# Rows of five of the eight experts picked by one-hot matrices on TensorE, three gathered by GpSimd, instead of four and four

**Profiler page.** How to read it: one execution, slowest core, us unless ns; L and a number is a source line. 1 busy time by engine, 2 the same in 40 slices (tenths; PEclk the granted TensorE clock), 3 DMA queues, 4 the chain that set the end, 5 groups by cost and what they waited for, 6 DMA issues and landing times.

```text
span 202.5 us, 2944 instructions
## 1 busy us (share of the span) xinstructions
PE 152.6 (75%) x925; PEld 124.3 (61%) x925; DVE 123.9 (61%) x445; ACT 89.4 (44%) x225; POOL 86.1 (43%) x102
## 2 busy tenths in 40 slices
PE   0669797465129869899977879999999999299800
PEld 0336475341027547788865667999989999198700
DVE  3686777659799987378685887578545633341100
ACT  4343665548141156455344132355655865253300
POOL 1170843258043102014412000366878788752671
PEclk9999999969655999999999799999999999859985
DMA  4999900003300000001112000024454323130210
GB/s 118 303 325 351 378 19 2 0 0 104 104 0 3 0 3 0 0 26 29 34 45 81 0 0 0 1 26 117 62 145 48 96 25 32 21 32 0 25 12 0
DMA packets 13182, 13.00 MB, mean 64 GB/s; under 512 B 1956, under 2 KB 10800, under 8 KB 13040
## 3 DMA queue, kind: packets, MB, share of 16 engines
q1 hardware_dynamic: 9840, 11.21, 17.6%
q0 software_dynamic: 3328, 1.61, 7.1%
HBM read 10.82 MB, written 2.36 MB: 65 GB/s over the span
## 4 chain that ended last, share of the span: by engine, by line
PE 58%; DVE 19%; issue 7%; ACT 6%; DMA 4%; POOL 3%; SPq 0%; DVEq 0%; POOLq 0%; ACTq 0%
PE bank L1031 9%; PE bank L725 6%; PE bank L696 5%; PE bank L981 5%; PE bank L1004 4%; PE bank L702 4%; PE bank L1009 4%; PE bank L1005 4%; PE bank L927 4%; POOL out L474 3%; PE bank L749 3%; DVE h L1237 2%; PE bank L1015 1%; DMA room<-z_rows,idx_g 1%; DVE nmax_a L1140 1%
## 5 line engine op out<-in xcount | busy, mean ns | idle before, releaser
L474 POOL DMA_INDIRECT out<-x,idx_s x24 | 37.0, 1542 | 31.6 <-issue 20.7
L1514 DVE TENSOR_TENSOR room<-bank,probsT 128x320 f32<-128x320 f32 x32 | 15.6, 487 | 20.1 <-ACT probsT L673 19.8
L1004 PE MATMUL bank<-xhl,whl 128*128 128x320 f32 x64 | 21.4, 342 | 1.1 <-ACT xhl L647 0.7
L1005 PE MATMUL bank<-xhl,whl 128*128 128x320 f32 x64 | 19.9, 318 | 0.0
L1031 PE MATMUL bank<-w,room 128*128 128x128 f32 (+1 forms) x144 | 19.8, 288 | 0.0
L1031 PEld LDWEIGHTS bank<-w,room 128*128 128x128 f32 (+1 forms) x144 | 17.8, 181 | 1.8 <-issue 1.2
L673 ACT ACTIVATE probsT<-bank 128x320 f32<-128x320 f32 x32 | 14.0, 438 | 7.8 <-PE bank L1009 6.9
L661 ACT ACTIVATE x<-bank,ws 128x128 f32<-128x128 f32 (+1 forms) x24 | 7.2, 361 | 19.7 <-PE bank L1031 14.6
L1009 PE MATMUL bank<-xhl,whl 128*128 128x320 f32 x64 | 15.2, 321 | 0.2 <-DVE xhl L1502 0.2
L1004 PEld LDWEIGHTS bank<-xhl,whl 128*128 128x128 f32 x64 | 12.6, 196 | 2.5 <-DVE room L1514 1.0
L460 POOL DMA_INDIRECT room<-z_rows,idx_g x12 | 11.9, 993 | 3.7 <-issue 3.7
(11 more groups left out here) (242 smaller groups left out, 358.9 us busy)
## 6 DMA issues: line engine op xcount, KB each, us to landing
w<-w_T SPq DMA_DIRECT2D x8, 512.0 KB, 3.7
w<-w_T SPq DMA_DIRECT2D x8, 256.0 KB, 9.3
keysT<-ctx_T SPq DMA_DIRECT2D x1, 1024.0 KB, 5.6
keys<-ctx_keys SPq DMA_DIRECT2D x1, 768.0 KB, 6.6
out<-x_wt SPq DMA_DIRECT2D x4, 128.0 KB, 1.8
z_rows<-z_a SPq DMA_DIRECT2D x4, 128.0 KB, 1.8
x<-x SPq DMA_DIRECT2D x1, 384.0 KB, 4.2
out<-x,idx_s POOLq DMA_INDIRECT x24
```

Of the source, the lines that this page charges most:

```text
L474: pool.indirect_dma_start(out_rows, bass.IndirectOffsetOnAxis(ap=idx_s[0:m, c, e:e + 1], axis=0), ye[0:m, e % 2, c, :], None, bounds_check ...
L1004: pe.matmul(dst, whl[:, e % 2, 0, cols], xhl[:, e % 2, 0, :], start=True, stop=False)
L1005: pe.matmul(dst, whl[:, e % 2, 1, cols], xhl[:, e % 2, 0, :], start=False, stop=False)
L1514: dve.tensor_tensor(he[:, e % 2, c, :], bank[2 * (n % 2) + 1][:, 0:CAP], silu[:, n % 2, :], ALU.mult)\
```

**Timings so far.**

| what | value |
| --- | --- |
| time, median of 3 runs | 204.01 us (202.93 to 204.27) |
| the profiled execution: its own time, and its span | 204.29 us, 202.5 us |
| PE busy | 152.6 us (75%) |
| DVE busy | 123.9 us (61%) |
| ACT busy | 89.4 us (44%) |
| POOL busy | 86.1 us (43%) |
| granted TensorE clock, mean | 0.916 |
| L474, scatters, 24 of them | 37.0 us of POOL, 1542 ns each |
| L460, gathers, 12 of them | 11.9 us of POOL, 993 ns each |
| L981, matmuls of `dispatch`, 64 of them | 10.3 us of PE, 313 ns each |
| L1461, one-hots of `hot_e`, 32 of them | 10.3 us of DVE, 390 ns each |

**Computes.**

```python
probs = ex / (ex.sum(-1, keepdims=True) + 1e-12)
top_p, top_i = jax.lax.top_k(probs, K)             # K = 2 experts of 8 for each token
...                                                # rank: a token's place in its expert's queue
cap = max(1, math.ceil(math.ceil(T * K * CF) / E)) # 320 slots for each expert
kept = rank < cap
pos = jnp.where(kept, rank, cap)
buf = jnp.zeros((E, cap, D), x.dtype).at[e_s, pos].set(xn[t_s], mode='drop')
gu = jnp.einsum('ecd,efd->ecf', buf, W12)          # 128 -> 2 x 512
g, u = (gu[..., :D_FF], gu[..., D_FF:])
h = jax.nn.silu(g) * u
y = jnp.einsum('ecf,edf->ecd', h, W3)              # 512 -> 128
y_slot = y[e_s, jnp.minimum(pos, cap - 1)] * (w_s * kept.astype(x.dtype))[:, None]
out = jnp.zeros((T, D), x.dtype).at[t_s].add(y_slot)
```

**Patch.** The number of experts whose rows come by one-hot matrices goes from four to five, so expert 4 goes over from `turn_rows` to `dispatch`. Nine gathers are left, for experts 5, 6 and 7. The table of gathers issued behind the scatters of each expert goes from 4, 3, 2, 2, 1 to 4, 3, 1, 1. `hot_e` runs for experts 0 to 4, and the tile of gathered rows has room for three experts.

```diff
-ND = 4
+ND = 5
 XG = NE - ND
...
-            GATHERED = (0, 4, 7, 9, 11, 12, 12, 12, 12)
+            GATHERED = (0, 4, 7, 8, 9, 9, 9, 9, 9)
```

**Effect.** The kernel now needs 1.5% less time.

The first comparison gave 201.74 us median after the change (199.89 to 203.86, 4 runs) against 204.14 us before (202.93 to 207.03, 4 runs): ratio 0.9847, 95% interval 0.9801 to 0.9892. A second, on another occasion and with more runs, gave 200.52 us (199.85 to 202.92, 6 runs) against 204.31 us (23 runs): ratio 0.981, interval 0.9773 to 0.9846. The kernel became faster, by 1.5% and 1.9%. The forecast was 199.6 us; the first median lies 0.5 us above its range, the second inside it.

The account below looks back on a forecast made before the run. TensorE was taken to bound the expert loop; removing its gather wait and low clock, less 1.93 us of added matmuls, was to start expert 6's scatters 4.4 to 4.6 us earlier, giving 199.6 us, range 198.6 to 201.2.

Parts of the forecast that it names:

- The wait and the low clock: TensorE's 3.68 us stop for expert 7's last gather and the 0.75 granted clock after it; both were to go.
- The sixteen matmuls: Ahead of the second half of expert 3's up projection: 2.35 us replacing three transposes of 0.42, adding 1.93 us to TensorE's path.
- VectorE's eight additional one-hots: 2.64 us more VectorE work, said to fall into its idle 2.99 us before 150.81 and delay nothing.
- Expert 6's down projection: Said to end on TensorE at 179.9 instead of 184.56, 4.7 us earlier, at full clock.
- The scatters of experts 4 and 5: GpSimd's scatters after the change, said to be at 166.9 for expert 4 and 174.1 for expert 5.
- The scatters: Starts of successive experts' scatters at least about 7.0 us apart, putting expert 6's at 181.2 to 181.5.
- the sum: The loop's added-up times: expert 6's down projection 4.7 us earlier, its scatters, 1.3 behind before, giving 4.4 to 4.6 gained.
- The gain in the stretch: 4.4 to 4.6 us gained by the earlier start of expert 6's scatters.
- the rest behind expert 6's scatters: From the start of expert 6's scatters to the end of the kernel: said to be unchanged.

**Why the prediction was right about the loop and too hopeful about the total.**

**The main cause.** TensorE waited 3.68 us for the last gather, which GpSimd had issued at the end of a full queue, and behind the wait its granted clock was at half speed (0.50 from 176 to 182 us). The change takes three gathers out of that queue, so the last one lands in time; both the wait and the low clock disappear, and the stretch from expert 0's down projection to the end falls from 72.9 us to 68.5 and 68.7 in two traces. Two thirds of it is clock: with only the idle wait filled by dummy matmuls, and the gather as late as before, the stretch was 70.2 us, 2.7 shorter. With the sixteen matmuls added but all twelve gathers still issued, the wait was 1.75 us, the clock stayed at full, and the stretch was 70.0. The further 1.3 to 1.5 us down to 68.5 to 68.7 came when the three unread gathers went as well, and with them the rest of the wait and 1.1 us of delay for the scatters of expert 4.

**What was right.** The wait and the low clock were named and went. The sixteen matmuls took 2.35 us, as read; their net price on TensorE's path was 1.7 us (how much earlier it finished expert 6 in a kernel without them) against 1.93 expected, since the first matmul behind the three transposes is itself 0.2 us longer. VectorE's eight additional one-hots were expected to fit into 2.99 us of idle time; they took 2.59 and left 0.47. Expert 6's down projection was expected to end 50.3 us into the stretch and ended at 50.1 (180.42 + 3.16 - 133.48). The scatters of experts 4 and 5 were expected at 37.3 and 44.5 and came at 37.1 and 44.4.

**A term that was mis-sized.** The scatters, GpSimd's three DMAs for each expert that add its result to the output, were taken to start, from one expert to the next, at least 7.0 us apart, which came from one pair of rows and put expert 6's at 51.6 to 51.9. They came at 52.1 and 52.2, because expert 5's last scatter took 3.2 to 3.3 us from issue to landing where the row read before had 2.5. GpSimd restarts only when all earlier scatters have landed, so the spacing was 7.0 to 7.8 us. Expert 6's scatters began 2.0 us behind its down projection, where the sum had 1.3 from the trace before. The gain in the stretch was 4.2 to 4.4 instead of 4.4 to 4.6. For the landing, the Trainium skill (DMA: Bandwidth & Descriptors, "Anatomy of one DMA") puts most of a DMA's fixed cost of about 2.0 us down to the confirmation of the write; the 2.5 to 3.3 us seen here, of which about 1.4 to 1.7 is the issue on GpSimd, would be in line with a wait of that kind, but no run here separates it.

**The step that failed.** The sum laid the gain on a time of 204 us and had no term for the part ahead of that stretch, the front, as if it always took the 129.6 us of the one trace. (That the rest behind expert 6's scatters stays as it is held: 16.6 us before, 16.4 after.) It does not: with the program unchanged there, the front took 129.6, 129.6, 129.8, 130.8, 130.8, 131.0, 131.1 and 133.5 us in eight traces of six kernels. The spans add up accordingly: 202.5 - 4.25 + 1.55 = 199.8 for the second trace of the changed kernel, 202.5 - 4.4 + 3.9 = 202.0 for the first. In the first trace of the changed kernel, 3.6 of the 3.9 us were lost between 73 and 86 us, where the granted clock from 70 to 85 us was 0.66; it was 1.00 there in both traces of the kernel before. In the second it was 1.00 there too. Of its 1.55 us, 1.09 were lost before 38 us, most of it at 13 to 17 us, where four transposes took 1.06 us instead of 0.60 (the clock column reads 1.00 so early in every trace), and the rest by 71 us, with a granted clock of 0.72 from 38 to 50 us instead of 0.86. The low clock at 70 to 85 us is not the change's own: it was 0.77 there in two kernels without the change, one with the last gather moved forward and one with fillers in the wait. The Trainium skill (TensorE: Matmul & The Clock Gate, "What's actually happening") says that the window in which the chip judges activity runs freely and does not start with the kernel, so that the point of a clock change differs from run to run; the two unlike clock lines of one and the same kernel agree with that.

**What stays open.** Both traces of the kernel before had the shortest front. A kernel that only reordered one gather and one that only added fillers in the loop, both without the change, had 130.8, so a longer front does not need the change; and the times of the kernel before themselves spread from 202.92 to 207.85 us. Nor does the change need a longer front. If each execution of the changed kernel had a loop stretch of 68.6 us, which only two of them show, its ten spans of 198.0 to 202.0 us give fronts of 129.4 to 133.4, five of them at most 130.1; with 72.9 us for each of 23 executions of the kernel before, theirs would be 128.2 to 133.2. These are estimates; their medians are 130.6 and 129.6. But whether the changed kernel meets a longer front more often than the kernel before, which would explain why the medians moved by 2.4 and 3.8 us and not by 4.3, the runs cannot say. Nor is it shown that the kernel before loses the clock behind its wait in every execution: its two traces are nearly the same. It was not tried to hold the clock up in the front of both.

**Why not more.** TensorE's added work did not set the price. With expert 4's gathers left out and no matmuls added (it was worked on expert 5's rows), TensorE finished expert 6 1.7 us earlier, and the stretch was 68.2 us, only 0.3 to 0.5 shorter: there the scatters of experts 5, 6 and 7 each began when those of the expert before had landed, and that chain set the end. Moving the last gather forward without removing any gave 71.0 us, 1.9 of the 4.3 us, because it made that chain begin later: expert 4's scatters started 39.6 us into the stretch, against 38.4 before and 37.1 with the change.

**What to carry to other kernels.**

When TensorE's wait ends on a DMA that GpSimd issues, read GpSimd's queue first: the transfer may be late because of what stands ahead of it, and taking work from that queue can be worth more than the TensorE time that replaces it. Price a wait of TensorE together with the low clock behind it; here the removal of a 3.7 us wait brought 4.3 us net of 1.7 us of added matmuls, and dummy matmuls in the wait alone brought 2.7. And compare stretches, not only spans: one trace gives one sample of the clock's course ahead of the change, and a median of few runs carries that spread.

**What the runs showed of the hardware.**

A wait of 3.68 us was followed by work at half clock in both traces of the kernel before: TensorE stood from 172.58 to 176.26, and the granted clock was 1.00 up to 175, 0.50 from 176 to 182 and 1.00 again from 183 (down projection 3.82 us instead of 3.00). A wait of 1.75 us in the same place was not. Fillers of 3.61 us that left 0.24 us idle kept the clock at full as well.

The last scatter of an expert took 2.5 to 3.3 us from the start of its issue to landing, and the next one started 0.7 to 0.8 us after that (184.84 to 185.61 in the first trace after). With TensorE's path 1.7 us shorter, the end came only 0.3 to 0.5 us earlier, though GpSimd is busy for only 41% of the changed kernel's span. That share is an average: where the scatters set the end, it is busy issuing for about 4.5 us of each round of 7.0 to 7.8 us, and the next round cannot start before the landing.
